# Large cross-attention: sums of exponentials spread by the transfer, inverted on all rows, and the output projection moved to the end of its step

### What does this kernel compute?

```python
def _mha(x, y, wq, wk, wv, li1_w, li1_b, ...):
    xn = _ln(x, lnx_g, lnx_b)
    yn = _ln(y, lny_g, lny_b)
    q = jnp.einsum('bsc,hcd->bhsd', xn, wq)
    k = jnp.einsum('btc,hcd->bhtd', yn, wk)
    v = jnp.einsum('btc,hcd->bhtd', yn, wv)
    a = jax.nn.softmax(jnp.einsum('bhsd,bhtd->bhst', q, k) * D ** (-0.5), axis=-1)
    o = jnp.einsum('bhst,bhtd->bhsd', a, v)
    o = o.transpose(0, 2, 1, 3).reshape(x.shape[0], x.shape[1], H * D)
    x_out = x + o @ li1_w + li1_b
    ...
```

### What was edited?

The transfer of the sums now writes each of the two rows of sums to 64 partitions, so that they stand on all 128. VectorE inverts them there in four pieces of 100 columns, two in step 2 and two in step 3, and weighs in step 3 from SBUF. The four spreading matmuls, their weights and two semaphores go. The projection waits for the last job's copy, and stands after `attend` in step 3 instead of before it; the output is added after the step's last maxima. The jobs go one place later each: the first at (4, 1) in place of (3, 2), the last two in step 0 of f = 1.

```diff
-    return [("spread_of_fourth", spread_of.reshape(8, 4 * 128)), ("wq_by_dim", by_dim("wq")), ("wk_by_dim", by_dim("wk")), ("wv_by_dim", by_dim("wv")),
+    return [("wq_by_dim", by_dim("wq")), ("wk_by_dim", by_dim("wk")), ("wv_by_dim", by_dim("wv")),
...
-    JOB_PLACES = ({(3, 2): 0, (4, 1): 1, (4, 2): 2, (5, 1): 3, (5, 2): 4}, {(0, 1): 5})
+    JOB_PLACES = ({(4, 1): 0, (4, 2): 1, (5, 1): 2, (5, 2): 3}, {(0, 1): 4, (0, 2): 5})
...
-        sums = st.sb("sums_by_head", [UNIT_HEADS, T])
-        inv = st.sb("sums_inv", [UNIT_HEADS, T])
+        sums = st.sb("sums_on_all_rows", [128, GROUP])
+        inv = st.sb("sums_inv", [128, GROUP])
...
             def load_sums(b, f):
                 sp.wait_ge(o_copied.sem, o_copied.at(b, f))
-                sp.dma_start(sums[:, :], oT[0:128:64, :].rearrange("s (h t) -> s h t", h=4)).then_inc(sums_loaded.sem, 16)
+                sp.dma_start(sums[:, :], oT[0:128:64, :].unsqueeze(1).to_broadcast([2, 64, GROUP])).then_inc(sums_loaded.sem, 16)
...
-            def invert(b, f):
-                dve.wait_ge(sums_loaded.sem, sums_loaded.at(b, 16 * f + 15))
-                nc.vector.reciprocal(inv[:, :], sums[:, :]).then_inc(inv_ready.sem, 1)
+            def invert(b, f, a):
+                if a == 0:
+                    dve.wait_ge(sums_loaded.sem, sums_loaded.at(b, 16 * f + 15))
+                nc.vector.reciprocal(inv[:, a * T:(a + 1) * T], sums[:, a * T:(a + 1) * T])
 
             def weigh(b, f):
-                dve.wait_ge(spread_made.sem, spread_made.at(b, f))
-                nc.vector.tensor_tensor(onT[:, f, :, :].rearrange("p a t -> p (a t)"), oT[:, :], m_ps[:, 0:GROUP], ALU.mult).then_inc(weighed.sem, 1)
+                dve.drain()
+                nc.vector.tensor_tensor(onT[:, f, :, :].rearrange("p a t -> p (a t)"), oT[:, :], inv[:, :], ALU.mult).then_inc(weighed.sem, 1)
...
                         maxima(d, 0)
+                        if finish and d == 3:
+                            invert(of, 1 - f, 2)
                         maxima(d, 1)
                         if f == 0 and more:
                             if d == 0:
@@ -1785,18 +1784,22 @@
                                 context_statistics(b + 1, 1)
                             if d == 1:
                                 normalise(b + 1)
-                        if finish and d == 1:
-                            invert(of, 1 - f)
                         if finish and d == 2:
+                            invert(of, 1 - f, 0)
+                        if finish and d == 3:
+                            invert(of, 1 - f, 3)
                             weigh(of, 1 - f)
+                        maxima(d, 2)
+                        if finish and d == 2:
+                            invert(of, 1 - f, 1)
                         if f == 0 and after and d == 3:
                             add_output(b - 1)
-                        maxima(d, 2)
...
-            invert(NB - 1, 1)
+            for a in range(4):
+                invert(NB - 1, 1, a)
...
-            def spread(b, f):
-                pe.wait_ge(inv_ready.sem, inv_ready.at(b, f))
-                for a in range(4):
-                    last = nc.tensor.matmul(m_ps[:, a * T:(a + 1) * T], spread_of[:, a, :], inv[:, :], start=True, stop=True)
-                last.then_inc(spread_made.sem, 1)
-
-            def project(b):
+            def project(b, more):
+                if more:
+                    pe.wait_ge(job_copied.sem, job_copied.at(b + 1, JOBS - 1))
                 pe.wait_ge(weighed.sem, weighed.at(b, 1))
...
                         extra(d, 1)
-                        if finish and d == 2:
-                            if f == 1 and more:
-                                pe.wait_ge(job_copied.sem, job_copied.at(b + 1, JOBS - 1))
-                            spread(of, 1 - f)
-                        if f == 0 and after and d == 3:
-                            project(b - 1)
                         if n >= 2:
                             attend(b, i, n - 2, after)
                             attend(b, i, n - 1, after)
                         elif after:
                             attend(b - 1, 1 - i, N - 2, True)
                             attend(b - 1, 1 - i, N - 1, True)
+                        if f == 0 and after and d == 3:
+                            project(b - 1, True)
                         extra(d, 2)
...
-            spread(NB - 1, 1)
-            project(NB - 1)
+            project(NB - 1, False)
```

More of the change, by code:

```diff
@@ L1469, in pack_cross_mha @@
     over_rows = lambda n: np.broadcast_to(w[p + n], (128, C_CTX))
-    spread_of = np.zeros((2, 4, 4, 2, C_CTX), np.float32)
-    for s in range(2):
-        for a in range(4):
-            spread_of[s, a, a, s] = 1.0
-    return [("spread_of_fourth", spread_of.reshape(8, 4 * 128)), ("wq_by_dim", by_dim("wq")), ("wk_by_dim", by_dim("wk")), ("wv_by_dim", by_dim("wv")),
+    return [("wq_by_dim", by_dim("wq")), ("wk_by_dim", by_dim("wk")), ("wv_by_dim", by_dim("wv")),
             ("wo_by_dim", w[p + "li1_w"].reshape(4, 128, C).transpose(1, 0, 2)), ("b_o", w[p + "li1_b"][None, :]),
@@ L1551, in cross_mha_stage @@
         top_ready, max_loaded = sem("max_ready", 2), sem("max_loaded", 32)
-        o_copied, sums_loaded, inv_ready = sem("o_copied", 2), sem("sums_loaded", 32), sem("inv_ready", 2)
-        spread_made, weighed = sem("inv_spread_made", 2), sem("attended_weighed", 2)
+        o_copied, sums_loaded = sem("o_copied", 2), sem("sums_loaded", 32)
+        weighed = sem("attended_weighed", 2)
         out_made, out_read = sem("out_made"), sem("out_read")
@@ L1806, in _ @@
             wq, wo = (w(n).rearrange("d (g c) -> d g c", g=4) for n in ("wq_by_dim", "wo_by_dim"))
-            spread_of = w("spread_of_fourth").rearrange("p (a c) -> p a c", a=4)
             pe.wait_ge(weights_scaled.sem, weights_scaled.at(0))
@@ L1905, in body @@
                     go = f == 0 or more
-                    of, finish = (b - 1, after) if f == 0 else (b, True)
                     def extra(d, place):
```

### Where does the old version spend its time?

The page is one execution under the profiler, slowest core; times in us unless marked ns, Lnnn a source line. Parts: engine busy times, 40 slices in busy tenths (PEclk is TensorE's granted clock), DMA queues, the critical chain, the costliest instruction groups (busy, mean ns, idle before and its releaser), DMA issues. The chain is left out here.

```text
span 5212.7 us, 75062 instructions
## 1 busy us (share of the span) xinstructions
PE 4142.1 (79%) x25244; PEld 2236.7 (43%) x25244; DVE 2922.5 (56%) x7156; ACT 1712.3 (33%) x2523; POOL 973.6 (19%) x868
## 2 busy tenths in 40 slices
PE   5668699999977579999967777883568799999962
PEld 2234344444445434444456655542234344444431
DVE  5566565566545546656456544336446566565646
ACT  0034244444432125545511210221144244444420
POOL 1246222222200121111011000000026222222100
PEclk8789699999988769999966877785679699999985
DMA  1000000000000110000000000220000000000000
GB/s 37 0 5 1 22 7 7 9 6 9 3 22 0 16 14 10 11 11 10 5 19 0 3 2 0 49 48 1 16 7 1 22 7 7 8 6 9 3 7 6
DMA packets 112820, 55.80 MB, mean 11 GB/s; under 512 B 102686, under 2 KB 108254, under 8 KB 111710
## 3 DMA queue, kind: packets, MB, share of 16 engines
q1 hardware_dynamic: 112606, 53.12, 4.3%
HBM read 50.59 MB, written 1.98 MB: 10 GB/s over the span
## 5 line engine op out<-in xcount | busy, mean ns | idle before, releaser
L1707 DVE TENSOR_REDUCE L_cross_score_max_parts<-L_cross_scores 128x1 f32<-128x512 f32 (+1 forms) x1344 | 815.1, 652 | 523.4 <-PE L_cross_scores L1853 515.1
L1966 ACT ACTIVATE L_cross_expsT<-L_cross_scoresT 128x800 f32<-128x800 f32 x768 | 608.6, 835 | 732.6 <-PE L_cross_scoresT L1868 732.4
L1868 PE MATMUL L_cross_scoresT<-L_cross_q,L_cross_keys 64*128 64x400 f32 x3072 | 617.1, 511 | 21.9 <-DMA L_cross_q<-L_cross_max_by_tile 21.9
L1877 PE MATMUL L_cross_attended<-L_cross_expsT,L_cross_z 128*64 128x400 f32 x3072 | 601.5, 513 | 0.0
L2219 DVE TENSOR_REDUCE L_cross_score_max_parts<-L_cross_scores 128x1 f32<-128x512 f32 (+1 forms) x624 | 391.4, 654 | 255.2 <-PE L_cross_scores L2320 252.2
L1853 PE MATMUL L_cross_scores<-L_cross_keys_half,L_cross_q_half 64*128 64x512 f16 (+1 forms) x1344 | 341.3, 379 | 44.1 <-DVE L_cross_score_max_parts L1707 36.8
L2453 ACT ACTIVATE L_cross_expsT<-L_cross_scoresT 128x800 f32<-128x800 f32 x352 | 275.5, 834 | 304.8 <-PE L_cross_scoresT L2335 304.8
L1868 PEld LDWEIGHTS L_cross_scoresT<-L_cross_q,L_cross_keys 64*128 64x128 f32 x3072 | 284.9, 189 | 162.1 <-issue 47.9
L1853 PEld LDWEIGHTS L_cross_scores<-L_cross_keys_half,L_cross_q_half 64*128 64x128 f16 x1344 | 92.2, 93 | 453.7 <-DVE L_cross_score_max_parts L1707 320.9
L1877 PEld LDWEIGHTS L_cross_attended<-L_cross_expsT,L_cross_z 128*64 128x64 f32 x3072 | 186.7, 136 | 226.5 <-issue 185.4
L2320 PE MATMUL L_cross_scores<-L_cross_keys_half,L_cross_q_half 128*128 128x512 f16 (+1 forms) x624 | 221.1, 394 | 4.5 <-DVE L_cross_score_max_parts L2219 3.7
(11 more groups left out here) (635 smaller groups left out, 7232.1 us busy)
## 6 DMA issues: line engine op xcount, KB each, us to landing
L_cross_ctx<-ctx_rows SPq DMA_DIRECT2D x48, 352.0 KB
L_cross_ctxT<-ctx_cols SPq DMA_DIRECT2D x32, 361.0 KB, 4.0
weights<-L_self_weights_in SPq DMA_DIRECT2D x2, 1218.0 KB, 6.1
weights<-L_experts_weights_in SPq DMA_DIRECT2D x1, 2306.5 KB, 8.4
weights<-L_cross_weights_in SPq DMA_DIRECT2D x2, 1153.0 KB, 5.4
weights<-L_experts_weights_in SPq DMA_DIRECT2D x1, 2199.0 KB, 8.2
weights<-L_rwkv_weights_in SPq DMA_DIRECT2D x1, 1700.5 KB, 14.0
weights<-L_mlp_weights_in SPq DMA_DIRECT2D x2, 643.5 KB, 3.9
```

The source lines that it names most:

```text
L1707: nc.vector.tensor_reduce(top3[:, at, k:k + 1], s_ps[s][:, 0:width], AX.X, ALU.max).then_inc(s_read.sem, 1)
L1868: last = nc.tensor.matmul(t_ps[n % 2][:, s, 0:GROUP], keys[i][on, c * 128:(c + 1) * 128], q[i][on, f * GROUP:(f + 1) * GROUP], start=True, ...
L1877: last = nc.tensor.matmul(o_ps[64 * s:64 * s + 64, 0:GROUP], z[i][:, c, 0, :], p[n % 4][:, s, :], start=(c == 0), stop=(c == STEPS_UNIT - 1))
L1966: nc.scalar.activation(p[n % 4][:, :, :], t_ps[n % 2][:, :, 0:GROUP], ACT.Exp, scale=scale).then_inc(exp_done.sem, 1)
```

### What were the times without the change?

| | before |
|---|---|
| time, median of 3 runs (lowest to highest) | 5204.15 us (5194.81 to 5228.36) |
| the profiled execution: its own time, its span | 5214.44 us, 5212.7 us |
| TensorE matmuls busy | 4142.1 us (79%) |
| VectorE busy | 2922.5 us (56%) |
| ScalarE busy | 1712.3 us (33%) |
| GpSimd busy | 973.6 us (19%) |

### What happened to the run time?

| | before | after |
|---|---|---|
| time, median (lowest to highest, runs) | 5214.18 us (5194.81 to 5228.36, 4) | 5281.86 us (5276.66 to 5294.19, 4) |
| span of the profiled execution | 5212.7 us | 5274.9 us |

A forecast was written before the change was run, and what follows sets the result against it. TensorE was taken as the limit, tied to VectorE within a step through the score banks. Losses of 1.15, 1.15 and 0.3 us per sequence, 2.6 us x 31 = 81 us slower, went with a forecast of 5278 us, range 5195 to 5325.

The forecast's parts named there:

- a saved spread: TensorE's line, twice per sequence: removing the spreading matmuls saves 1.06 us each, 66 us over about 31 sequence turns.
- VectorE's lag: Steps 2 and 3: four reciprocals (3.02 us) among the maxima make the weighing late, so TensorE stands 2.2 us.
- The reciprocal: VectorE, each unit: length goes by columns, 756 ns per 100 columns, so four take 3.0 us.
- The wait before the projection: f = 0: TensorE reaches the projection at 1030.3 us, the weighing is ready at 1032.5, so it stands 2.2 us.
- The job of the keys: One place later, it may hold the first scores of f = 1 by 0.3 us.
- the steady loss: Each sequence: net 1.15 us for f = 0, 1.15 for f = 1 and 0.3 for the keys, 2.6 us slower.
- the net loss: f = 0: 2.2 us standing for the weighing against 1.06 saved, 1.15 us net.
- the delay: f = 1, no projection: reciprocals and weighing between the maxima of step 3 delay scores by 2.2 us, net 1.15.
- The strongest counter-argument: VectorE's idle time before scores absorbs its lag, half the stall vanishes, the saved spread wins: about 5170 us.
- The sum of 81 us: Whole kernel: 2.6 us per sequence x 31 sequences, 81 us slower.

### Why was the prediction right in its sum and wrong in two of its terms?

**The main cause.** The change makes VectorE invert four pieces of 100 columns per unit in place of one, in the two steps where it also reduces up to three pairs of score maxima each, and the weighing that the projection needs comes after all of them. TensorE, the limit of these stages, stands for it: 1.91 us before every projection, and between its scores in the other unit (in the second stage its waits for score maxima grew from 10.5 to 18.1 us). With one of the four reciprocals kept and nothing else changed back, the kernel took 5160.1 us against 5212.86 us before; with all four it took 5281.86 us. So the rest of the change is worth about 53 us, and the three reciprocals cost about 120 us and more than eat it. Within the units of the two stages the profiles give 40 and 98 us of these; what is left lies outside them, and no run shows why.

**What was right.** The forecast was 5278 us, slower, by a saved spread set against VectorE's lag; measured were 5281.86 us.
- The removed spread was put at 1.06 us of TensorE's line. The last unit of each stage, where nothing crowds VectorE, fell from 17.60 to 16.54 us.
- The reciprocal was taken to go by columns, not partitions: 762 ns on 128 partitions after 756 on 8.
- The wait before the projection was forecast at 2.2 us and is 1.91. TensorE came to it as forecast, 5.24 us after the first pair of maxima began (5.25 in the forecast). VectorE was quicker, 7.09 us to the end of the weighing for 7.46: its rows overlap a little, so that the next instruction starts 1.20, 1.21 and 1.13 us after a pair of maxima starts, not the 1.29 that the forecast gave each.
- The job of the keys, one place later, was to hold the first scores of f = 1 by 0.3 us. TensorE now waits for GpSimd's copies of the keys in 30 sequences, 0.33 us each and 9.7 us in all; before the change it did not.

**What was wrong: the size of the steady loss.** The forecast gave each half of a sequence 1.15 us net, 2.6 us with the keys, over 31 sequences 81 us. Away from the loop's turn and from falls of the clock, a sequence takes 54.30 us after and 53.05 us before: 1.25 us, so about 39 us over 31 sequences.
- In f = 0 the net loss is 0.57 us, not 1.15. The wait is 0.3 us shorter than forecast, and the jobs' later places, beside the 0.33 us of the keys, take a job of some 0.6 us out of this unit and put it into that of f = 1: 1.91 + 0.33 - 1.06 - 0.60 = 0.58.
- In f = 1 the delay was put at 2.2 us by likeness to f = 0, not worked out. This is the term that was mis-sized. With one reciprocal kept the unit takes 24.04 us for 25.32, so the three others cost 1.28 us there. That is about 1 us of the 1.35 by which the sequence was put too high. The last pairs of maxima in that unit are narrower (420 columns, 1.03 to 1.10 us), which may be part of it; no run shows that.

The strongest counter-argument, that idle time of VectorE takes up half of its lag, fits f = 1 in size, where 1.28 of 2.2 us came, and not f = 0, where 1.91 of 2.2 came. It was not enough to change the sign.

**What was missed: the turn of the loop and the clock.** Most of the rest of the loss came from a term that the forecast did not have. In the first stage the six units at a turn of the loop, where the engines go back to its start, lose 3.49 us each, 20.9 us in all, where other units of f = 0 lose 0.57. At the turn VectorE stands with nothing in the profile that holds it (5.15 us in one wait, where it had been 2.73 and 1.97 in two), and TensorE for VectorE: 3.28 us, in place of 2.72. That is only some 0.6 us more. But after it two attends took 2.93 us in place of 1.56, and the projection, after its own new wait, 2.72 in place of 1.99: the granted clock of that unit was 0.91, where a unit with a turn had 1.00 before. Slow attends followed at all six turns, and at one of six before. Filling TensorE's waits at the turn with matmuls that nothing reads brought the mean of the six from 35.26 to 33.28 us; where the clock held at 1.00, in four of the six, the unit took 32.66 to 32.80 us. So about 2 us of a turn's loss are the clock. What makes it fall stays open: with one reciprocal kept TensorE waited 2.60 to 2.80 us at the turn, about as long as before the change (2.40 to 2.72), had no second wait of more than 0.34 us before the projection, and still ran slow attends at all six turns. Neither the longer wait nor the three reciprocals are needed for it. The Trainium skill's page "TensorE: Matmul & The Clock Gate" (Part 1: The HAM clock gate) says that the clock has two levels, 1.2 and 2.4 GHz, and that the lower one is the default, which activity releases; the trace agrees with two levels, by attends of 2.93 and 1.56 us. The Trainium skill's page "Runtime: NRT & Kernel Launch" (Instruction fetch mechanics) says that a taken branch can make an engine stand while instructions are fetched. The 5.15 us at the turn in the first stage would fit that; the second stage, which runs the same loop, shows 0.24 us there, and no run here shows why.

Three units of the second stage with a fall of the clock add 5.3 us (their steady share in it), and what lies outside the units 4.3 us. In the last there is another cost that the forecast did not have: at the end of a stage nothing hides the transfer of the sums, and the last projection starts 9.1 us after its issue, in place of 5.1 and 4.2, 8.8 us for the two stages; the rest outside the units was 4.5 us shorter. The sum of 81 us on the 5204.15 us known then would be 5285 us; the forecast of 5278 us stands lower without a reason given. That it came within 4 us of the measured time is therefore partly luck: a steady loss put twice too large stood in for terms that were missing.

### What carries over to other kernels?

An operation taken off the busiest engine is paid for where its result is next needed. Before moving work to an engine that is idle on average, lay out that engine's instructions between the last moment its inputs exist and the first moment its result is waited for; here 5.9 us of work almost without a gap stood before a wait of the limiting engine, although VectorE was busy only two thirds of the stage. And price a long wait of TensorE at more than its length: after waits of 2.6 to 3.4 us at the turn two attends took up to 2.94 us in place of 1.56, though after waits of 2.4 to 2.7 us before the change they mostly did not, and which it will be was not settled.

### What was not expected of the hardware?

Spreading two rows over 64 partitions each did not go faster on more DMA engines. As one transfer with two rows as its slowest dimension it ran at a share of 0.13 of 16 engines, 51 GB/s, and the sums could be used 5.7 us after its issue. As two transfers with 64 as the slowest dimension it began at a share of 0.90, but 37 GB/s, and the sums could be used after 7.1 us. The Trainium skill's page "DMA: Bandwidth & Descriptors" (Why a DMA increments its semaphore by 16 and not by 1) says that the slowest dimension sets how many engines take part: the shares agree. That all packets of such a transfer read the same partition, and that this is what holds it, is argued from these two shapes and not shown.

Small matmuls without any use made a stretch shorter: put into TensorE's waits at a turn, 24 instructions more brought the unit from 36.07 to 32.80 us, with TensorE's clock at 1.00 for 0.91. It held so at four of six turns, and in a unit without a turn the same matmuls cost 2.5 us.
